# Float32 in half arrays for the first two stages, and identity products on TensorE

### What is the reference?

```python
# x: (8, 1024, 64); adj: (1024, 1024), rows normalised, float32
def conv(x, A, embedding, weight, bias):            # stage 1: D = 16, K = 3
    w = einsum('nd,dkio->nkio', embedding, weight)
    As = [eye(N), A, 2 * A @ A - eye(N)]
    x_g = einsum('knm,bmc->bnkc', stack(As), x)
    return einsum('bnki,nkio->bno', x_g, w) + embedding @ bias
def relu_layers(z, net_params, A):                  # stage 2
    for w in net_params.reshape(2, 64, 64):
        z = relu((A @ z) @ w)
    return z
x = layernorm(x + conv(x, adj, ...))
x = layernorm(x + relu_layers(x, net_params, adj))
x = layernorm(x + graph_attention(x, adj, ...))     # 8 heads and an output layer
x = layernorm(x + hypergraph_attention(x, H, adj, ...))
```

### Which lines change?

The adjacency and the features stay in float32. `diffuse` sends each chunk's features to the two column halves of the array, one for the even and one for the odd node chunks, so that the result fills 128 partitions with 512 columns. The products with the convolution weights and with the 64 by 64 weights use the two row halves of the array. The split tiles, the folds and the later turns go. The adjacency rows are loaded in stage one. `keep_busy` issues products of the identity with itself that nothing reads: four behind each adjacency chunk of the first diffusion, and groups of five and six in all layer norms but the last. Marked "..." are parts left out, removed lines of the stages among them.

```diff
-def diffuse(nc, k, pe, z, out, ready=None):
-
-    for mc in range(k.NC):
-        if ready is not None:
-            pe.wait_ge(ready, mc + 1)
-        for a in (k.at_hi, k.at_lo):
-            for half in range(k.N // 512):
-                cols = slice(half * 512, (half + 1) * 512)
-                last = nc.tensor.matmul(out[:, cols], z[:, mc, :, :].rearrange("p s f -> p (s f)"), a[:, mc, cols],
-                                        start=mc == 0 and a is k.at_hi, stop=mc == k.NC - 1 and a is k.at_lo)
+def keep_busy(nc, k, out, count):
+    for _ in range(count):
+        nc.tensor.matmul(out[:, 0:P], k.ident[:, :], k.ident[:, :], start=True, stop=True)
+def half_rows(t):
+    return slice(t * 64, (t + 1) * 64)
+def own_columns(row, t):
+    return row.rearrange("p (j t n) -> p t j n", t=2, n=P)[:, t, :, :]
+def diffuse(nc, k, z, out, chunks):
+    for c in chunks:
+        for t in range(2):
+            last = nc.tensor.matmul(out[half_rows(t), :].rearrange("p (j n) -> p j n", n=P), z[:, c, :], own_columns(k.at[:, c, :], t),
+                                    start=c == 0, stop=c == k.NC - 1)
     return last
...
                 for c in range(NC):
...
+                    sp.dma_start(k.at[:, c, :], adjT[c * P:(c + 1) * P, :]).then_inc(adj_loaded[c], 16)
+                    if c == 1:
+                        sp.dma_start(embT[:, :], embT_dram).then_inc(bias_loaded, 16)
+                        sp.dma_start(bias_sb[:, :], bias).then_inc(bias_loaded, 16)
                 for half in range(2):
                     sp.dma_start(w_raw[half * F:(half + 1) * F, :, :], weight.rearrange("i t o d -> i t (o d)")).then_inc(w_loaded, 16)
                 sp.dma_start(emb_sb[:, :, :], emb.rearrange("(c p) d -> p c d", p=P)).then_inc(w_loaded, 16)
...
                 constants(sp)
+                for c in range(NC):
+                    sp.dma_start(k.adj[:, c, :], adj[c * P:(c + 1) * P, :]).then_inc(k.adj_loaded[c], 16)
...
+                def times_weights(j, orders):
+                    for i in orders:
+                        for col in range(CH):
+                            cols = slice(col * 512, (col + 1) * 512)
+                            for t in range(2):
+                                last = nc.tensor.matmul(y[j % 2][t][:, cols], turned_orders[i][half_rows(t), j * P:(j + 1) * P], w_raw[half_rows(t), i, cols],
+                                                        start=i == 0, stop=i == K - 1)
+                    return last
+                pe.wait_ge(ident_ready, 1)
+                pe.wait_ge(x_loaded, 16)
+                for j in range(G):
+                    last = nc.tensor.transpose(k.wide[0][:, turned_at(j)], k.xn[:, 2 * j:2 * j + 2, 0, :].rearrange("p c f -> p (c f)"), k.ident[:, :])
+                last.then_inc(x_turned, 1)
                 for c in range(NC):
...
+                    pe.wait_ge(adj_loaded[c], 16)
+                    last = diffuse(nc, k, xn, prod[0], range(c, c + 1))
+                    keep_busy(nc, k, k.pair, 4)
+                    if c == 2:
+                        pe.wait_ge(bias_loaded, 32)
+                        for b in range(NC):
+                            nbias = nc.tensor.matmul(k.wide[1][:, b * O:(b + 1) * O], embT[:, b * P:(b + 1) * P], bias_sb[:, :], start=True, stop=True)
+                        nbias.then_inc(nbias_ready, 1)
+                last.then_inc(prod_ready, 1)
+                pe.wait_ge(cheb1T_ready, 1)
+                for j in range(G):
+                    last = nc.tensor.transpose(k.pair[:, turned_at(j)], turned_orders[1][:, j * P:(j + 1) * P], k.ident[:, :])
+                last.then_inc(cheb1_turned, 1)
+                pe.wait_ge(w_loaded, 16 * 3)
+                pe.wait_ge(xT_act, 1)
+                pe.wait_ge(xT_dve, 1)
                 pe.wait_ge(bias_added, 1)
...
+                times_weights(0, (0,))
+                pe.wait_ge(cheb1_act, 1)
+                pe.wait_ge(cheb1_dve, 1)
+                diffuse(nc, k, cheb1, prod[1], range(NC)).then_inc(prod_ready, 1)
+                times_weights(0, (1,))
+                pe.wait_ge(cheb2T_ready, 1)
+                times_weights(0, (2,)).then_inc(y_ready, 1)
+                for j in range(1, G):
+                    if j >= 2:
+                        pe.wait_ge(y_read, 2 * (j - 1))
+                    times_weights(j, range(K)).then_inc(y_ready, 1)
             @block.scalar
             def _(act):
...
+                act.wait_ge(x_turned, 1)
+                nc.scalar.activation(turned_orders[0][:, 0:Q], k.wide[0][:, 0:Q], ACT.Copy).then_inc(xT_act, 1)
                 act.wait_ge(prod_ready, 1)
...
+                nc.scalar.activation(turned_orders[1][:, :], prod[0], ACT.Copy).then_inc(cheb1T_ready, 1)
+                act.wait_ge(cheb1_turned, 1)
+                nc.scalar.activation(rows(cheb1[:, 0:G, :]), k.pair[:, 0:Q], ACT.Copy).then_inc(cheb1_act, 1)
             @block.vector
             def _(dve):
...
                 nc.vector.memset(k.hyper.w_ind[F:P, 0:F], 0.0).then_inc(gram_zeroed, 1)
                 dve.wait_ge(ident_ready, 1)
                 nc.vector.tensor_tensor(k.fold[:, :], k.ident[:, 0:F], k.ident[:, F:2 * F], ALU.add).then_inc(const_ready, 1)
...
+                dve.wait_ge(x_turned, 1)
+                nc.vector.tensor_copy(turned_orders[0][:, Q:2 * Q], k.wide[0][:, 512:512 + Q]).then_inc(xT_dve, 1)
+                dve.wait_ge(nbias_ready, 1)
+                nc.vector.tensor_tensor(rows(x_biased[:, :, :]), rows(xn), k.wide[1][:, 0:NC * O], ALU.add).then_inc(bias_added, 1)
+                dve.wait_ge(cheb1_turned, 1)
+                nc.vector.tensor_copy(rows(cheb1[:, G:NC, :]), k.pair[:, 512:512 + Q]).then_inc(cheb1_dve, 1)
+                dve.wait_ge(prod_ready, 2)
+                nc.vector.scalar_tensor_tensor(out=turned_orders[2][:, :], in0=prod[1], scalar=2.0, in1=turned_orders[0][:, :], op0=ALU.mult, op1=ALU.subtract).then_inc(cheb2T_ready, 1)
                 for c in range(NC):
...
+                    j, t = divmod(c, 2)
                     emb_b = emb_sb[:, c, :].unsqueeze(1).broadcast_to([P, O, D])
...
+                    if t == 0:
+                        dve.wait_ge(y_ready, j + 1)
+                    if c >= 2:
+                        dve.wait_ge(summed_ready, c - 1)
+                    nc.vector.tensor_tensor(weighted[c % 2][:, :, :], y[j % 2][t][:, :].rearrange("p (o d) -> p o d", d=D), emb_b, ALU.mult).then_inc(y_read, 1)
+                    dve.wait_ge(y_read, c + 1)
                     nc.vector.reduce_sum(summed[:, c, :], weighted[c % 2][:, :, :], axis=AX_X).then_inc(summed_ready, 1)
                 dve.wait_ge(summed_ready, NC)
                 dve.wait_ge(bias_added, 1)
...
             @block.tensor
             def _(pe):
                 for l in range(L):
...
+                    if l == 1:
+                        pe.wait_ge(z_act, 1)
+                        pe.wait_ge(z_dve, 1)
+                    diffuse(nc, k, x if l == 0 else z, k.wide[0][:, l * 512:(l + 1) * 512], range(NC)).then_inc(prod_ready, 1)
                     pe.wait_ge(w_loaded, 32)
...
+                    pe.wait_ge(aggT_ready, l + 1)
+                    for j in range(G):
+                        for t in range(2):
+                            last = nc.tensor.matmul(mixed_at[t][:, j * F:(j + 1) * F], aggT[half_rows(t), j * P:(j + 1) * P], w2[half_rows(t), l, :], start=True, stop=True)
                     last.then_inc(mixed, 1)
             @block.scalar
             def _(act):
...
                 for l in range(L):
                     act.wait_ge(prod_ready, l + 1)
...
+                    nc.scalar.activation(aggT[:, :], k.wide[0][:, l * 512:(l + 1) * 512], ACT.Copy).then_inc(aggT_ready, 1)
                     if l == 0:
                         act.wait_ge(mixed, 1)
...
+                        nc.scalar.activation(own_chunks(z[:, :, :], 0), by_chunk(mixed_at[0]), ACT.Relu).then_inc(z_act, 1)
...
+                add_up_degrees(range(3)).then_inc(const_step, 1)
+                dve.wait_ge(mixed, 1)
+                nc.vector.tensor_scalar(own_chunks(z[:, :, :], 1), by_chunk(mixed_at[1]), 0.0, None, ALU.max).then_inc(z_dve, 1)
+                add_up_degrees(range(3, NC)).then_inc(const_step, 1)
                 dve.wait_ge(const_step, 2)
                 nc.vector.tensor_scalar(degree[:, :], degree[:, :], 1.0, None, ALU.max).then_inc(const_step, 1)
                 dve.wait_ge(const_step, 3)
                 nc.vector.reciprocal(k.rdeg[:, :], degree[:, :]).then_inc(rdeg_step, 1)
...
                 dve.wait_ge(mixed, 2)
...
+                for t in range(2):
+                    nc.vector.scalar_tensor_tensor(out=own_chunks(x, t), in0=by_chunk(mixed_at[t]), scalar=0.0, in1=own_chunks(x, t), op0=ALU.max, op1=ALU.add).then_inc(done, 1)
-def layer_norm(nc, k, tag, products=None, read_products=None):
+def layer_norm(nc, k, tag, products=None, read_products=None, last=False):
     G, F = k.NC, k.F
...
```

(153 more changed lines are left out.)

3 lines of the change are left out of this document (removed).

### Where does the old version spend its time?

One profiled execution on the slowest core, in us unless ns is written; L12 is line 12 of the kernel. 1 busy time (PEld: TensorE's weight loads), 2 busy tenths in 40 slices (PEclk: granted clock), 3 DMA queues, 4 the chain that ended last, 5 costly groups with the idle time before them and its releaser, 6 DMA issues. The chain is left out here.

```text
span 552.2 us, 6760 instructions; the slowest of 8 cores (541.5 to 552.2 us)
## 1 busy us (share of the span) xinstructions
PE 459.8 (83%) x2526; PEld 252.1 (46%) x2526; DVE 398.6 (72%) x526; ACT 299.9 (54%) x455; POOL 92.5 (17%) x53
## 2 busy tenths in 40 slices
PE   2599957838799999999999999876766879999982
PEld 1377845622455454545454545442452433343322
DVE  2532876436999797979888888517936689999954
ACT  2421120032787677776776777623733287889831
POOL 1000000000000000000000000000003058799950
PEclk9859987766999999999999999987995889999995
DMA  7962007204000000000000000000004000000000
GB/s 209 227 117 69 0 1 221 88 1 153 0 1 2 1 0 1 2 0 2 1 1 0 2 2 1 0 1 0 1 1 153 1 1 0 1 0 1 1 0 19
DMA packets 13615, 17.70 MB, mean 32 GB/s; under 512 B 8960, under 2 KB 10240, under 8 KB 13456
## 3 DMA queue, kind: packets, MB, share of 16 engines
q1 hardware_dynamic: 13584, 17.28, 11.5%
HBM read 17.02 MB, written 0.26 MB: 31 GB/s over the span
## 5 line engine op out<-in xcount | busy, mean ns | idle before, releaser
L665 DVE TENSOR_TENSOR l_scaled_scores<-wide,adj_rows 128x1024 f32<-128x1024 f32 x72 | 88.0, 1222 | 22.0 <-PE wide L478 21.3
L598 ACT ACTIVATE l_probs<-l_probs,l_neg_max 128x1024 f32<-128x1024 f32 x72 | 82.8, 1150 | 33.4 <-DVE l_neg_max L677 33.4
L609 ACT ACTIVATE l_probs_t<-pair 128x512 f32<-128x512 f32 x144 | 77.8, 592 | 31.6 <-PE pair L490 31.4
L490 PE MATMUL pair<-ident,l_probs 128*128 128x128 f32 x576 | 78.2, 279 | 16.5 <-ACT l_probs_t L609 8.7
L677 DVE CUSTOM_DVE_ANT_0 l_probs<-l_scaled_scores,l_probs 128x1024 f32<-128x1024 f32 x72 | 87.7, 1218 | 0.1
L490 PEld LDWEIGHTS pair<-ident,l_probs 128*128 128x128 f32 x576 | 61.6, 140 | 55.6 <-ACT l_probs L598 30.3
L478 PE MATMUL wide<-l_keys,l_xt 64*128 64x512 f32 x256 | 73.5, 655 | 0.7 <-ACT l_keys L637 0.7
L503 PE MATMUL spare<-l_probs_t,xn 128*64 128x256 f32 x480 | 65.1, 392 | 0.0
L672 DVE TENSOR_SCALAR l_probs<-l_scaled_scores 128x1024 f32<-128x1024 f32 x72 | 53.1, 738 | 7.6 <-PE pair L490 7.6
L503 PEld LDWEIGHTS spare<-l_probs_t,xn 128*64 128x64 f32 x480 | 29.1, 136 | 47.6 <-issue 33.7
L1166 DVE SCALAR_TENSOR_TENSOR adj_rows<-l_hT,l_agg_e,wide 128x1024 f32<-128x1024 f32 x32 | 40.8, 1278 | 2.4 <-PE wide L954 1.7
(11 more groups left out here) (258 smaller groups left out, 611.7 us busy)
## 6 DMA issues: line engine op xcount, KB each, us to landing
adj_rows<-in_adjT SPq DMA_DIRECT2D x8, 512.0 KB, 12.4
adj_rows<-in_adj SPq DMA_DIRECT2D x8, 512.0 KB, 9.8
adjT_early<-in_adjT SPq DMA_DIRECT2D x1, 2048.0 KB, 8.0
l_adjT_late<-in_adjT SPq DMA_DIRECT2D x1, 2048.0 KB, 7.7
l_w_raw<-in_weight SPq DMA_DIRECT2D x2, 768.0 KB, 20.9
l_whT<-in_WhT SPq DMA_DIRECT2D x2, 256.0 KB, 8.3
l_wh<-in_Wh SPq DMA_DIRECT2D x2, 256.0 KB, 5.0
l_maskT<-in_HT SPq DMA_DIRECT2D x2, 256.0 KB, 3.7
```

What stands on the lines that cost most here:

```text
L490: last = nc.tensor.transpose(k.pair[:, mc * P:(mc + 1) * P], a.probs[q % 3][:, mc * P:(mc + 1) * P], k.ident[:, :])
L598: nc.scalar.activation(a.probs[q % 3][:, :], a.probs[q % 3][:, :], ACT.Exp, bias=a.neg_max[:, col:col + 1], scale=-1.0, accum_out=a.sums[: ...
L609: nc.scalar.activation(a.probs_t[n % 2][:, h * G:(h + 1) * G, turned_columns(c)], turned_block[:, h * G:(h + 1) * G, :], ACT.Copy).then_in ...
L665: nc.vector.tensor_tensor(by_parity(a.scaled_scores[q % 2][:, :]), by_parity(k.wide[q % 2][:, :]), adj_by_parity(q % NC), ALU.mult).then_i ...
```

### What were the times without the change?

| what | value |
|---|---|
| median of 3 runs (lowest to highest) | 553.56 us (553.37 to 554.54) |
| the profiled execution's own time; span of its slowest core | 553.95 us; 552.2 us |
| cores, spans | 541.5 to 552.2 us |
| busy: TensorE, its weight loads, DVE, ScalarE, GpSimd | 459.8, 252.1, 398.6, 299.9, 92.5 us |
| granted TensorE clock, share of full: 30 to 40 us, 82 to 88 us, 99.9 to 105.5 us | 0.50, 0.50, 0.50 |
| the same: 50 to 60 us, 88 to 94 us, 105.5 to 111 us | 1.00, 0.96, 0.99 |
| transposed adjacency: a 512 KB chunk, from issue to landing | 12.4 us (median of 8) |
| convolution weights (issued at 6.45 us) and embeddings (at 7.68 us) | 20.9 and 21.0 us to landing |

### What was predicted before the run?

The prediction took stages one and two and their norms as a serial chain through TensorE, DVE and ScalarE. Gains of 14 + 7.5 + 3 less 13 made 11.5 us less: 542 us, range 533 to 549.

### Did it help?

Run time went down by 2.7%.

The changed kernel takes 538.51 us (536.95 to 540.18 in four runs) against 553.46 us: a ratio of 0.9726, with a 95% interval of 0.9693 to 0.9759, or some 15 us less. The forecast was 542 us in a range of 533 to 549. Medians here are over all runs, and ratios leave out runs with a low granted clock, as one of the four without any identity products (559.28 us, with the cores of one die at a mean of 0.86).

A forecast was written before the change was run, and what follows sets the result against it.

The forecast's parts named there:

- stage one: From the adjacency chunks to the first norm: ends near 63 us, 14 us earlier.
- both signs: Stages one and two get shorter, by 14 and 7.5 us; the layer norms grow, by 13 us in all.
- stage two: From the first norm's end, with two diffusions: takes about 24 us, 7 to 8 us less.
- The halves overlap: In the diffusions, float32 column halves run at once, so eight chunks take about 7 us.
- six pairs of row halves: Reading of row halves already in the kernel: six pairs in 4.52 us, 0.75 to 0.85 us a pair.
- The prediction's way to slower: Array halves do not overlap with 512-column float32 streams: three diffusions gain 7 us each, about 580 us; slower 0.04.
- the start of the first diffusion's copy at 25.5 us: In stage one: from 25.5 us, copy, turn and copy take 1.7 us, then a wait to 29 us.
- DVE's first read of a node product at 41.5 us: In stage one: DVE's first read comes near 41.5 us, 13 us earlier.
- The norms' identity products: In three layer norms: about 0.35 us a product; each norm grows by 4 to 5 us, 13 in all.
- The clock's return: At the start of the attention and the hypergraph stage: a warmer clock may give back some 3 us.

### Why was the prediction right, and which of its terms were off?

The main cause of the measured outcome is the float32 chain in half arrays. With that chain, which includes the earlier load of the adjacency rows, and no identity products, the kernel took 530.64 us against 554.2 us, a ratio of 0.9569; the layer norms' identity products alone, put into the old kernel, made it 562.18 us. The change, with both, took 538.51 us. The forecast of 542 us, in a range of 533 to 549, had the direction and both signs right, and several of its terms were off. That the total came within 4 us is in part luck: stage one gave 3 us less than forecast, and stage two 4.5 us more.

- The halves overlap, as said. The prediction took about 7 us for a diffusion of eight chunks, from column and row halves that the kernel already used; it measured 7.09 us three times. With the two halves taken one after the other, the same records took 12.29 us at full clock and up to 16.27 us at a lower one. The kernel then took 569.38 us as timed; its cores whose clock stayed up took 549.4 us on average, against 534.1 with the halves side by side. The prediction's way to slower, no overlap at all, put 7 us on each of three such diffusions; at full clock it is 5.2. The Trainium skill, page "TensorEngine Tiling (Array Packing)", section Overview, gives a speedup of up to 2 where the small dimension is 64 or less; the trace agrees, with 12.29 to 7.09 us, or 1.73, at the same full clock.

- One reading under that term was wrong. A float32 product is two records, so the twelve records in 4.52 us that the prediction took for six pairs of row halves are three pairs, 1.51 us each, at a granted clock of 0.63. At full clock one such pair alone, four records, takes 1.13 us in the old kernel, and the eight pairs of a diffusion take 0.89 us each. The prediction's 0.75 to 0.85 us came near by luck, as the misreading and the low clock nearly cancel. The full-clock pair in the old kernel:

```profile
380.56 1.13 PE L478 MATMUL wide<-l_xt_halves,l_xt 64*128 64x512 f32 x4 [0.73 <-DVE l_scaled_scores L665]
```

- Stage one was over-estimated: 14 us were forecast, 10.99 us came. The step that failed is the start of the first diffusion's copy at 25.5 us, and with it DVE's first read of a node product at 41.5 us. It left out the four identity products behind each adjacency chunk: with them, TensorE needs some 2.1 us a chunk and is still busy when the last chunk is there, so the first diffusion is copied at 31.00 us and the first node product is read at 45.10 us. Taking them away moved the copy to 23.87 us and the read only to 44.52 us, as TensorE then waited for the embeddings until 29.43 us and ran on at a lower clock, with 3.78 us for the next products where the forecast had 1.8. So the missed term did not cost the kernel anything, but the time was not there to be gained.

- Stage two was under-estimated: 7 to 8 us were forecast, 12.0 us came (82.52 to 113.88 us in the old kernel, 75.80 to 95.19 us in the changed one). The diffusions fell as forecast, from 9.7 and 10.1 us to 7.09 each. The missed term lies between them. In the old kernel's timeline:

```profile
93.05 0.61 PE L39 MATMUL wide<-at_lo,l_z 128*128 128x512 f32 x2
93.70 0.60 ACT L285 ACTIVATE l_aggT<-wide 128x512 f32<-128x512 f32 x1 [10.52 <-PE wide L39]
94.77 1.22 DVE L295 TENSOR_REDUCE l_degree<-adj_rows 128x1 f32<-128x1024 f32 x1 [0.88 <-DMA adj_rows<-in_adj]
96.02 0.69 DVE L314 COPY l_aggT<-wide 128x512 f32<-128x512 f32 x1
...
96.86 1.97 PE L277 MATMUL spare<-l_w,l_aggT 128*128 128x64 f32 x16 [3.20 <-DVE l_aggT L314]
...
100.24 1.22 PE L39 MATMUL wide<-at_hi,l_z 128*128 128x512 f32 x2 [1.41 <-DVE l_z L316]
```

  DVE's half of the copy stood behind a degree sum that waited for adjacency rows just being loaded; from the end of one diffusion to the start of the next went 6.6 us. With the copy on ScalarE alone, the rows loaded in stage one, three sums ahead in place of four, and mixing products in row halves (1.11 us in place of 1.97), it is 2.5 us. The other cores of the old kernel's trace tell part of it. On three of the eight cores the rows were there in time, DVE copied as soon as the products were done, and the gap is 4.26 us; on the others it is 4.92 to 8.75 us. So on the slowest core some 2.3 of the 4.1 us are the wait for rows, and 1.8 us are the rest, which was not taken apart.

- The norms' identity products cost nearly what was forecast: 13 us, 4 to 5 in each norm, were forecast, and 11.26 us were measured, 4.25, 2.76 and 4.25 in the three, as the difference of the norms with and without them. The price of one was taken as 0.35 us from the Gram products; the second norm's 52 records, 26 products in 7.58 us, make it 0.29 us at a granted clock of 0.79, and the same 26 put into the old kernel took 6.04 us at 1.00, or 0.23 us each. At 21 or 26 products a norm of 5 to 6 us is too short for them, and they queue in front of the next stage.

- The clock's return was put in the wrong place. It was forecast as 3 us, with no row behind the figure, at the openings of the attention and the hypergraph stage. At the attention's opening TensorE ran at a granted clock of 0.57 with the norm's identity products and 0.50 without, so little came there. The hypergraph stage gained 2.2 us up to its last norm, and stage two's first diffusion 2.0 us (9.09 us without the norms' identity products, 7.09 with), which the forecast had counted in stage two. Against 11.26 us of cost these 4.2 us do not pay: without the norms' identity products the kernel took 529.69 us.

### What carries over to other kernels?

Work that is to keep an engine's clock up has to end before the wait that it fills; otherwise the next stage queues behind it. Its price (here 0.23 to 0.29 us a product, 11 us in all) and what the clock returns (4 us) are read from the same trace, and the two parts of a change are timed alone. Where an operand is only 64 wide, as here, float32 in two array halves can replace a split into two float32r parts, but it paid only with neighbouring products in different halves: the order of two loops was worth some 15 us on cores whose clock stayed up, and 31 us as timed. A time of the slowest core can hide such a difference; the granted clock of each core shows it.

### What did the runs show of the hardware?

With the two halves taken one after the other, the granted clock of the profiled run stood at 0.81, between the two levels of 1.2 and 2.4 GHz, in stretches between 51 and 66, 82 and 96, and 150 and 210 us; all eight cores show it from 81.6 to 96.5 and from 150 to 175 us. That was not expected. In the changed kernel all eight cores ran at 0.99 or 1.00 from 127 to 350 us, with TensorE busy for some 95% of the time. The Trainium skill, page "TensorE: Matmul & The Clock Gate", section Part 1, tells of a peak-current limit that takes a die to 13/16 of the clock, or 0.8125, once three of its cores run dense products; the measured 0.81 agrees. The three cores and the whole die were not borne out here, and the measurement decides: the changed kernel stayed at full clock with eight busy cores, and in three of the five runs with the halves in turn one die had two cores at a mean of 0.91 to 0.92 and two at 0.95 to 0.96. The low clock came in all five runs with this order, and in one run of twenty of the changed kernel and the four other variants. Why this order of products brings it on stays open.

Clock that was paid for can be lost in a short wait, but not on every core. On the slowest core of the changed kernel the second norm's identity products end at 103.09 us at a granted clock of 1.00, and four turns follow at 104.21, also at 1.00; yet the products at 106.11 us run at half clock, with 2.08 us for four records. The waits of 1.11 and 1.28 us before the turns and the products are the same on all eight cores, but the four records take 2.08 us on four cores, 1.71 and 1.93 us on two, and 1.13 us, at full clock, on two. What decides it stays open.
